# Last stage of a four-layer graph kernel: bias in the column shift, four chunks per turn, and a shift added in PSUM

## The edit

The first pass now only scales; b is no longer added to the chunks, and the second pass adds a column shift worked out from the mean and b. Both passes run four chunks per turn. In the third pass VectorE multiplies by gamma; TensorE writes beta into PSUM (a matrix of ones times beta in three bfloat16 parts) and adds the chunk through an identity; VectorE takes maximum and X from PSUM. The multiplication for the next pair of chunks stands between the mean and the variance of this pair. `thirds(betas, vecs[4])` makes the parts of beta before the third pass.

```diff
@@ -1104,9 +1105,17 @@
             turns(act, NC // 2, squares3)
             answer(ybuf[:, 0:H], tbuf[:, 0:H], ACT.Sqrt, bias=epsc, scale=1.0 / N)
 
-            def nodes3(q):
-                norms2(q * 2 + NC + IT, q * 2 + NC + IT + 1)
-            turns(act, NC // 2, nodes3)
+            def nodes3(q, more=True):
+                c = q * 2
+                for s in range(2):
+                    act.wait_ge(s_mb, c + s + 1 + NC)
+                    act.activation(sqb[s], stg[s], ACT.Square, scale=H ** -0.5).then_inc(s_qb, 1)
+                for s in range(2):
+                    act.wait_ge(s_va, c + s + 1 + 2 * NC)
+                    act.activation(sm3[s][2], sm3[s][1], ACT.Sqrt, bias=epsc).then_inc(s_sd, 1)
+            with act.Fori(0, NC // 2 - 1) as q:
+                nodes3(q)
+            nodes3(NC // 2 - 1, more=False)
 
 
         @block.tensor
@@ -1435,6 +1444,21 @@
                     colsum(1, c, lambda h: sqrs[s][:, h * NCOL // 2:(h + 1) * NCOL // 2],
                            not is_reg(c) and c == 0, not is_reg(c) and c == NC - 1).then_inc(s_bm, 1)
             turns(pe, NC // 2, squares3)
+
+            def nodes3(q):
+                c = q * 2
+                for s in range(2):
+                    pe.wait_ge(s_y1, c + s + 1 + NC)
+                    tick(q)
+                    for h in range(2):
+                        pe.matmul(psum[:, 2 * s + h, 0:NCOL // 2], oneP,
+                                  betas.unsqueeze(1).to_broadcast([P, CH // 2, H]), start=True, stop=False)
+                for s in range(2):
+                    pe.wait_ge(s_y1, c + s + 1 + NC)
+                    for h in range(2):
+                        mm = pe.matmul(psum[:, 2 * s + h, 0:NCOL // 2], ident[:, :], halves(yrow[s], h), start=False, stop=True)
+                    mm.then_inc(s_zd, 1)
+            turns(pe, NC // 2, nodes3)
 
 
         @block.vector
@@ -2036,15 +2060,18 @@
             dve.wait_ge(one.sc[0], 16 * IT)
 
 
-            note(V.tensor_scalar(brest, vecs[1], 1.0, None, ALU.mult))
-            link(V.tensor_copy(bpart[:, 0, :], vecs[1]))
-            link(V.tensor_tensor(brest, brest, bpart[:, 0, :], ALU.subtract))
-            link(V.tensor_copy(bpart[:, 1, :], brest))
-            link(V.tensor_tensor(brest, brest, bpart[:, 1, :], ALU.subtract))
-            note(V.memset(oneP, 1.0))
-            note(V.tensor_scalar(betas[0:64, :], bpart[0:64, 0, :], 1.0 / 64, None, ALU.mult))
-            note(V.tensor_scalar(betas[64:96, :], bpart[64:96, 1, :], 1.0 / 32, None, ALU.mult))
-            note(V.tensor_scalar(betas[96:128, :], brest[96:128, :], 1.0 / 32, None, ALU.mult))
+            def thirds(to, v):
+
+                note(V.memset(oneP, 1.0))
+                link(V.tensor_copy(bpart[:, 0, :], v))
+                link(V.tensor_tensor(brest, v, bpart[:, 0, :], ALU.subtract))
+                link(V.tensor_copy(bpart[:, 1, :], brest))
+                link(V.tensor_tensor(brest, brest, bpart[:, 1, :], ALU.subtract))
+                note(V.tensor_scalar(to[0:64, :], bpart[0:64, 0, :], 1.0 / 64, None, ALU.mult))
+                note(V.tensor_scalar(to[64:96, :], bpart[64:96, 1, :], 1.0 / 32, None, ALU.mult))
+                note(V.tensor_scalar(to[96:128, :], brest[96:128, :], 1.0 / 32, None, ALU.mult))
+                sync()
+            thirds(betas, vecs[1])
             own.renew()
 
             def row_mean(c, s):
@@ -2232,53 +2259,84 @@
                 v = step(V.tensor_tensor(a, a, bc(smax[:, bass.ds(c * CH, CH)]), ALU.mult))
                 yield
                 need(v)
-                v = step(V.tensor_tensor(a, a, vec(vecs[2]), ALU.add))
-                yield
                 zero3(c, v)
 
             def center3(c):
                 a = acc[:, bass.ds(c * CH, CH), :]
-                v = step(V.tensor_tensor(a, a, vec(mean3), ALU.subtract))
+                v = step(V.tensor_tensor(a, a, vec(shift3), ALU.add))
                 yield
                 zero3(c, v)
 
-            def pairs3(chain):
+            def quads3(chain):
                 own.renew()
-                with dve.Fori(0, NC // 2 - 1) as q:
-                    together(chain(q * 2), chain(q * 2 + 1))
+                with dve.Fori(0, NC // 4 - 1) as q:
+                    together(*(chain(q * 4 + k) for k in range(4)))
                     own.renew()
-                together(chain(NC - 2), chain(NC - 1))
-            pairs3(scale3)
+                together(*(chain(NC - 4 + k) for k in range(4)))
+            quads3(scale3)
             dve.wait_ge(s_bm, NC)
             link(V.tensor_reduce(mean3, psum[:, 0, 0:NCOL // 2].rearrange("p (j c) -> p c j", c=H), AX.X, ALU.add))
             link(V.tensor_scalar(mean3, mean3, 1.0 / N, None, ALU.mult))
-            pairs3(center3)
+            link(V.tensor_tensor(shift3, mean3, vecs[2], ALU.add))
+            link(V.tensor_tensor(shift3, vecs[2], shift3, ALU.subtract))
+            quads3(center3)
+            thirds(betas, vecs[4])
             dve.wait_ge(s_bm, 2 * NC)
             ask(V.tensor_reduce(tbuf[:, 0:H], psum[:, 1, 0:NCOL // 2].rearrange("p (j c) -> p c j", c=H), AX.X, ALU.add))
             link(V.reciprocal(ubuf[:, 0:H], ybuf[:, 0:H]))
             link(V.tensor_tensor(vecs[3], vecs[3], ubuf[:, 0:H], ALU.mult))
 
-            def chain3(c, s):
-                js = bass.ds(c * CH, CH)
-                y = v3(rows_[s])
-                v = step(V.tensor_tensor(y, acc[:, js, :], vec(vecs[3]), ALU.mult))
-                yield
-                need(v)
-                v = step(V.tensor_tensor(y, y, vec(vecs[4]), ALU.add))
-                yield
-                need(v)
+            def gamma3(c, s):
+                if is_reg(c) or c > 1:
+                    dve.wait_ge(s_zd, c - 1 + NC)
+                    tick(c)
+                V.tensor_tensor(v3(yrow[s]), acc[:, bass.ds(c * CH, CH), :], vec(vecs[3]), ALU.mult).then_inc(s_y1, 1)
+
+            def mean3_(c, s):
+                dve.wait_ge(s_zd, c + 1 + NC)
+                wait(dve, s_n3, c - 1)
                 tick(c)
-                v = step(V.scalar_tensor_tensor(y, y, 0.0, X[:, js, :], ALU.max, ALU.add))
-                yield
-                need(v)
-                yield from norm(rows_[s], sqrs[s], sums[s], X[:, js, :], c + NC + IT)
-                dve.sem_inc(s_n3)
-
-            def nodes3(q):
+                v = step(V.scalar_tensor_tensor(stg[s].rearrange("p (h j c) -> p h j c", h=2, c=H), sums_(s), 0.0,
+                                                X[:, bass.ds(c * CH, CH), :].rearrange("p (h j) c -> p h j c", h=2), ALU.max, ALU.add))
+                yield
+                need(v)
+                v = step(V.tensor_reduce(sm3[s][1], v3(stg[s]), AX.X, ALU.add))
+                yield
+                need(v)
+                v = step(V.tensor_scalar(sm3[s][0], sm3[s][1], 1.0 / H, None, ALU.mult))
+                yield
+                need(v)
+                V.tensor_tensor(v3(stg[s]), v3(stg[s]), bc(sm3[s][0]), ALU.subtract).then_inc(s_mb, 1)
+
+            def var3(c, s):
+                dve.wait_ge(s_qb, c + 1 + NC)
+                V.tensor_reduce(sm3[s][1], v3(sqb[s]), AX.X, ALU.add).then_inc(s_va, 1)
+                yield
+
+            def out3(c, s):
+                dve.wait_ge(s_sd, c + 1 + 2 * NC)
+                v = step(V.reciprocal(sm3[s][3], sm3[s][2]))
+                yield
+                need(v)
+                tick(c)
+                V.tensor_tensor(X[:, bass.ds(c * CH, CH), :], v3(stg[s]), bc(sm3[s][3]), ALU.mult).then_inc(s_n3, 1)
+
+            def nodes3(q, more=True):
+                c = q * 2
+                together(mean3_(c, 0), mean3_(c + 1, 1))
+                if more:
+                    gamma3(c + 2, 0)
+                    gamma3(c + 3, 1)
+                together(var3(c, 0), var3(c + 1, 1))
+                together(out3(c, 0), out3(c + 1, 1))
                 own.renew()
-                together(chain3(q * 2, 0), chain3(q * 2 + 1, 1))
-                own.renew()
-            turns(dve, NC // 2, nodes3)
+            gamma3(0, 0)
+            gamma3(1, 1)
+            own.renew()
+            nodes3(0)
+            with dve.Fori(1, NC // 2 - 1) as q:
+                nodes3(q)
+            nodes3(NC // 2 - 1, more=False)
 
 
 # ---- launch: one core; inputs and outputs as the reference has them ----
```

More of the change, by code:

```diff
@@ L384, in build @@
         r2buf, n2buf, x2buf, pbuf, zbuf2 = ybuf, tbuf, ubuf, A1[:, 5300:5684], A1[:, 5700:6084]
-        mean3 = A1[:, 5300:5300 + H]
+        mean3, shift3 = A1[:, 5960:5960 + H], A1[:, 6010:6010 + H]
+        sm3 = [[A1[:, 5376 + 16 * (4 * s + a):5376 + 16 * (4 * s + a) + CH] for a in range(4)] for s in range(2)]
         onehf = oneh[:, :, :].rearrange("p k c -> p (k c)").bitcast(F32)
```

## What the kernel has to compute

```python
def _L3_gnn_ref(x, edge_index, W, b, gamma, beta):
    ...
    agg = jax.ops.segment_sum(msg, dst, num_segments=N) + b
    mean = jnp.mean(agg, axis=0)
    var = jnp.mean(jnp.square(agg - mean), axis=0)
    y = (agg - mean) * jax.lax.rsqrt(var + BN_EPS) * gamma + beta
    return jax.nn.relu(y)
...
x = _layernorm(x + _L3_gnn_ref(x, edge_index, L3_gnn_W, L3_gnn_b, L3_gnn_gamma, L3_gnn_beta), axis=-1)
```

## Baseline

| what | value |
|---|---|
| time, median of 3 (lowest, highest) | 3845.89 us (3844.64, 3849.73) |
| the profiled execution: its time, its span | 3848.01 us, 3846.2 us |
| VectorE (DVE) busy over the span | 2467.8 us, 64% |
| TensorE (PE) busy over the span | 2123.7 us, 55% |
| first pass of the last stage | 3568.6 to 3627.7 us |
| second pass | 3627.7 to 3667.0 us |
| third pass | 3668.8 us to the end |
| DVE busy, 3700 to 3750 us | 46.23 of 50 us |
| PE's granted clock, 3580 to 3588, 3660 to 3668 us | 1.00 |
| PE's granted clock, 3672 to 3684 us | 0.50 |
| line 2060, DVE, 128x672 out of PSUM, and line 2264, the same size out of SBUF | 853 and 854 ns mean |

### Profiler output for the unedited kernel

How to read it: one execution, slowest core, us unless ns; L and a number is a source line. 1 busy time by engine, 2 the same in 40 slices (tenths; PEclk the granted TensorE clock), 3 DMA queues, 4 the chain that set the end, 5 groups by cost and what they waited for, 6 DMA issues and landing times.

```text
span 3846.2 us, 67927 instructions
## 1 busy us (share of the span) xinstructions
PE 2123.7 (55%) x17349; PEld 1775.7 (46%) x17350; DVE 2467.8 (64%) x6799; ACT 665.7 (17%) x1652; POOL 1857.8 (48%) x1973
## 2 busy tenths in 40 slices
PE   3657999930067667775788323344688522333610
PEld 2446899930045555554555222344577422233300
DVE  6454555568877666775588755555777545556788
ACT  1310000035522112111245300000233200000121
POOL 0257776610058888888000377777000277777000
PEclk9855555555555676776899655555555555555855
DMA  3744443311167788996444111111111111111023
GB/s 104 249 117 119 120 116 101 93 58 63 55 142 130 137 155 151 166 167 94 137 177 161 53 19 19 19 19 17 20 29 31 29 19 19 19 19 18 1 43 57
DMA packets 593862, 313.56 MB, mean 82 GB/s; under 512 B 481512, under 2 KB 547095, under 8 KB 593784
## 3 DMA queue, kind: packets, MB, share of 16 engines
q1 hardware_dynamic: 499144, 266.59, 25.5%
q0 software_dynamic: 94080, 45.66, 10.6%
q10 hardware_dynamic: 560, 0.40, 0.0%
HBM read 185.76 MB, written 126.71 MB: 81 GB/s over the span
## 4 chain that ended last, share of the span: by engine, by line
DVE 15%; DMA 12%; issue 11%; POOL 5%; PE 4%; ACT 3%; DVEq 1%; POOLq 1%; ACTq 0%; SPq 0%
DMA A<-tab,idx 11%; POOL A L730 4%; PE psum L1372 2%; DVE A L1862 1%; DVE A L1859 1%; PE psum L1420 1%; ACT A L1063 1%; DVE A L1870 1%; POOL idx L720 1%; ACT X L1092 1%; DVE ACC L2235 1%; DVE A L1853 1%; DVE X L1870 1%; DVE A L2181 1%; DVE A L2184 1%
## 5 line engine op out<-in xcount | busy, mean ns | idle before, releaser
L730 POOL DMA_INDIRECT A<-tab,idx x1176 | 1140.8, 970 | 418.9 <-issue 281.6
L821 POOL DMA_INDIRECT agg<-ACC x392 | 613.7, 1566 | 152.7 <-issue 132.4
L1810 DVE TENSOR_TENSOR ACC<-ACC,psum 128x98 f32 (+5 forms) x1176 | 357.6, 304 | 373.7 <-PE psum L1221 190.1
L1221 PE MATMUL psum<-A 128*128 128x49 f32 x2320 | 522.3, 414 | 70.7 <-DVE A L1783 43.8
L1372 PE MATMUL psum<-A,oneh 128*128 128x48 bf16 x6960 | 346.5, 214 | 363.4 <-DVE A L1800 359.3
L1221 PEld LDWEIGHTS psum<-A 128*128 128x128 f32 x2320 | 505.5, 330 | 87.4 <-DVE A L1783 57.9
L1372 PEld LDWEIGHTS psum<-A,oneh 128*128 128x128 bf16 x6960 | 323.7, 116 | 376.0 <-issue 376.0
L720 POOL COPY idx<-gsrc 128x4 int32 (+1 forms) x294 | 60.0, 204 | 688.7 <-DMA tab<-ACC 349.1
L1369 PE MATMUL psum<-oneb,oneh 128*128 128x1 bf16 x1160 | 176.8, 179 | 356.7 <-DVE A L1800 353.7
L1369 PEld LDWEIGHTS psum<-oneb,oneh 128*128 128x128 bf16 x1160 | 137.9, 119 | 370.1 <-issue 340.9
L1786 DVE TENSOR_SCALAR oneh<-iota,relc 128x256 bf16<-128x256 f16 (+2 forms) x784 | 204.5, 329 | 101.6 <-DVE ACC L1810 62.1
(11 more groups left out here) (315 smaller groups left out, 3862.9 us busy)
## 6 DMA issues: line engine op xcount, KB each, us to landing
agg<-A SPq DMA_DIRECT2D x196, 200.0 KB
ACC<-agg SPq DMA_DIRECT2D x112, 350.0 KB, 5.1
A<-srcrow SPq DMA_DIRECT2D x49, 512.0 KB
A<-tab,idx POOLq DMA_INDIRECT x1176, 2.4
tab<-ACC SPq DMA_DIRECT2D x49, 324.0 KB, 2.2
tabh<-oneh SPq DMA_DIRECT2D x28, 504.0 KB, 2.9
A<-relrow SPq DMA_DIRECT2D x49, 256.0 KB
ACC<-tabh SPq DMA_DIRECT2D x15, 720.0 KB
```

Source lines behind the costliest of these rows:

```text
L730: pool.indirect_dma_start(to(g * Q + k), None, table[:, :], bass.IndirectOffsetOnAxis(ap=idx[:, g, k:k + 1], axis=0)).then_inc(s_ga[g * Q ...
L821: pool.indirect_dma_start(aggs[k][:, :], bass.IndirectOffsetOnAxis(ap=tgt[o][:, k:k + 1], axis=0), osum[o][:, k, 0:C1], None, compute_op=A ...
L1221: mm = pe.matmul(psum[:, 2 * g + k // 2, at:at + C0], oneh0[:, g * Q + k, tile[w]], gat[:, g * Q + k, 0:C0], start=True, stop=True)
L1810: link(V.tensor_tensor(a, a, ps, ALU.add))
```

## On the chip

Change in run time: -1.2%.

With the change the kernel takes 3798.76 us (median, 3795.18 to 3800.59), before 3845.4 us in the same comparison: 46.6 us less, a ratio of 0.9875 with a 95% interval of 0.9858 to 0.9892. The two profiled executions have spans of 3846.2 and 3798.5 us.

| stretch | before | after | difference |
|---|---|---|---|
| start of the span to the first scaling | 3568.57 | 3570.01 | +1.44 |
| first pass, to the reading of the column sums | 59.12 | 35.67 | -23.45 |
| second pass, to the reading of the squares' sums | 39.29 | 39.86 | +0.57 |
| third pass, to the end | 179.22 | 152.96 | -26.26 |
| whole span | 3846.2 | 3798.5 | -47.7 |

A forecast was written before the change was run, and what follows sets the result against it. VectorE was taken to bound the first and third pass, ScalarE and TensorE the second. Savings of 22 - 0.5 + 20.5 = 42 us gave 3804 us, between 3797 and 3813.

The forecast's parts named there:

- First pass: 22 us forecast: First pass, 28 chunks: without the bias add TensorE bounds at 1.12 us per chunk, some 36.5 us, removing 22 us.
- 31.4, 2.5 and 2 us: First pass on TensorE: 31.4 us for all chunks, 2.5 us before the first sum, about 2 us for low-clock start.
- Second pass: 0.5 us more forecast: Second pass: unchanged at its ScalarE and TensorE bound; first signal 1.5 us later, shift operations 0.5 us; about 0.5 us more.
- Third pass: 20.5 us forecast: Third pass: 13 turns each save 1.8 us, less 2.8 us for the exposed first product; 20.5 us saved.
- I take 10.6 us a turn: Third pass: a turn falls from 12.39 to 10.6 us, with 0.2 to 0.4 us perhaps lost to TensorE.
- The first product of the third pass: Start of the third pass: the exposed first product costs 2.8 us, taken off the saving of 13 turns.
- The way to end slower: TensorE at low clock: some 30 us per column pass, 2 us in 14 third-pass turns; about 3890 us, slower 0.01.

## Review

### Why the prediction was right

The forecast was 3804 us, between 3797 and 3813; the time is 3798.8 us, and the gain 46.6 us instead of 42. The main cause is that two full-size additions on each of 28 chunks left VectorE, which bounded both passes that had them. With the bias add gone and two chunks per turn kept, the first pass fell from 59.1 to 38.1 us; with the add of beta alone left out of the kernel before, it took 3816.2 us instead of 3837.9 us, 21.6 us less. TensorE, which took up the add of beta, had the room for it.

- **First pass: 22 us forecast, 23.45 us in the traces.** The step was that without the bias add TensorE becomes the bound, at 1.12 us a chunk plus the start. It holds: after the change TensorE works 34.4 us without a pause, and VectorE waits 8.08 us for it at the end, against 1.82 us before. With the column passes changed alone the kernel took 3813.2 us against 3837.9 us. The removed add is worth 21.0 us, and four chunks per turn, on top of it, 2.4 us. The sum of this step is inexact: its terms, 31.4, 2.5 and 2 us, make 35.9 us and not 36.5 us, and 59.1 less 36.5 is 22.6 us and not 22. Two of the terms were off, in opposite directions: TensorE's first sum starts 1.24 us after the first scaling and not 2.5 us, since the bias add that stood between is gone, and the start at the low clock cost 3.0 us (34.4 less 31.4) and not 2. That 35.9 us lies so near to the measured 35.67 us is in part luck.
- **Second pass: 0.5 us more forecast, 0.57 us more in the traces.** The step was that it is bound by ScalarE's squares and TensorE's sums. TensorE's stretch has the same length as before (36.35 us, before 36.37 us) and starts 0.49 us later, for the two small operations of the shift. What the wider turn saves on VectorE went into its waiting at the end, 10.28 us instead of 6.80 us. The eight operations that make beta's three parts are hidden there: with the column passes changed alone, and those operations left out, the pass was no shorter (39.98 us).
- **Third pass: 20.5 us forecast, 26.26 us in the traces.** This is the term that was mis-sized, by two parts: about 4.1 us in the 13 turns and 1.6 us at the start. In the turns the step that failed is "I take 10.6 us a turn"; it is 10.24 us. From 12.39 us the forecast took off 1.54 us for the add of beta and most of the 0.66 us of waiting at the turn, and put on 0.2 to 0.4 us for TensorE. The add was right: leaving it alone out of the kernel before made a turn 10.86 us. TensorE was right as well: the second maximum starts 0.25 us late, and with beta written into PSUM ahead of the gamma product the gap went and most turns took 9.98 us. The turn's end was under-rated: from the start of the products into X to the next turn's first operation there were 2.22 us and are now 1.51 us, 0.71 us off. And the 0.15 us for which VectorE waited on ScalarE's first square went too, since the gamma product stands there now. The sum 12.39 - 1.54 - 0.71 - 0.15 + 0.26 gives 10.25 us. With the wait for the products into X put back at the end of each turn of the changed kernel, a turn took 11.04 us.
- **The first product of the third pass: 2.8 us forecast as exposed.** VectorE did wait 2.84 us for TensorE ahead of the first maximum. But the forecast counted the saved add of beta for 13 pairs only, and the first pair's add, 1.54 us, is gone as well. So the first maximum starts 6.11 us after the reading of the squares' sums, where it was 4.90 us: 1.2 us later and not 2.8. This start depends on TensorE's clock, which was about 0.7 over its first burst; where it was 1.00, in the kernel that writes beta ahead of the gamma product in all turns but the first, the first maximum started after 4.95 us. So the size of this term is in part luck.
- **The way to end slower** was TensorE at the low clock through the column passes and 2 us of waiting in each turn of the third. In the first pass the clock was low for the first few microseconds only (0.50 from 3570 to 3574 us, 0.73 in the next four). In the third pass it is low at the start of every burst from the third on, and costs only 0.25 us a turn, since 5.2 us pass on VectorE from the start of the gamma products to the first maximum of the pair.

What is left open: four chunks per turn with the bias add kept wasn't tried, nor was the gamma product in another place; only the changed kernel's last turn, which has no gamma product between mean and variance, shows the 0.15 us again (1.68 us from the subtraction of the mean to the sum of the squares, against 1.54 us for the subtractions alone). The 1.44 us by which the first scaling starts later lie ahead of the changed passes, and no run explains them; executions of one kernel differ by more (3795.18 to 3800.59 us).

### What to carry to other kernels

Before moving an operation to another engine, work out the pass's time on each engine: the gain ends where the next engine becomes the bound, here at 1.12 us a chunk on TensorE, which left the wider turn only 2.4 us to bring. A constant added by TensorE in PSUM can be nearly free for VectorE if the product that TensorE needs is made ahead of other work: here, 5.2 us ahead, it cost 0.25 us a turn, and nothing once beta, which doesn't depend on that product, was written before it. Look also at how a loop's turn ends: waiting for the last result at the end of a turn cost 0.7 to 1.0 us in these two loops, and none of it where the next turn waited for just the buffers that it needs. And when two variants differ by a microsecond or two, look at TensorE's granted clock in both before you name a cause: here TensorE's work of the second pass was 1.1 us shorter in the one run that had 1.00 where the kernels before and after the change had 0.58 and 0.57.

### What the runs showed of the hardware

- Reading PSUM instead of SBUF cost VectorE next to nothing at this size: maximum and add over 128x672 f32 takes 854 ns mean with its first input in PSUM, and 850 ns with both in SBUF before. The Trainium skill (VectorE: DVE Perf Modes, "The TRN2 errata — SBUF-src ops pay a fixed extra latency per instruction") has a fixed 120 cycles for an operation out of PSUM and 58 for one out of SBUF, that is 62 more; these rows don't show it, and the measurement decides.
- A gap that the profile labels "issue" can be a wait: the 0.17 us ahead of the second maximum, so labelled in 12 turns, belonged to TensorE: it went when TensorE alone wrote beta earlier.
- TensorE's granted clock at the start of the same stretch differed between kernels whose TensorE code is the same there: 0.57 in the changed kernel and 1.00 with two chunks per turn, four microseconds into the second pass, where TensorE took 36.35 and 35.25 us; and about 0.7 or 1.00 over the first burst of the third pass, where the first maximum came after 6.11 or 4.95 us.
- The same wait at the end of a turn cost 0.71 us in one loop and 1.0 us in another, so its price is to be read from the loop at hand.
